# Routing of phase 2's first chunk moved into phase 1, and most weight groups turned inside that chunk

### What is the reference?

```python
x = x + xattn0(layernorm(x), ctx_512, Wq, Wk, Wv, Wo, bo)         # 16 heads of 64
x = x + ffn0(layernorm(x), Wg, routing_bias, W1, W2, W3, Ws1, Ws2, Ws3)
x = x + xattn1(layernorm(x), ctx_512, itok, proj_in, proj_out)    # 8 experts
x = x + ffn1(layernorm(x), w_gate, w_up, w_down)                  # quantised

def ffn0(x, ...):                       # 8 routed experts (top 4) and a shared one
    gate = x @ Wg.T + routing_bias
    mask = one_hot(top_k(gate, 4)).sum(-2)
    weights = softmax(where(mask > 0, gate, -inf)) * mask
    out = swiglu(x, Ws1, Ws2, Ws3)
    eo = [swiglu(x, W1[e], W2[e], W3[e]) for e in range(8)]
    return out + sum_e(eo[e] * weights[..., e])
```

### What does the change do?

The routing of chunk 0 becomes stages `e_norm`, `e_constants`, `e_turn`, `e_logits`, `e_compare`, `e_ties`, `e_ranks`, `e_turned` of the last chunk of phase 1, with a ring H on the score banks. Five of the 19 weight groups are turned ahead of chunk 0; the other 14 are turned one per unit, through one bank (ring L), in units 0 to 13 of chunk 0. In phase 1 both halves of the transposed scores take their float matmuls ahead of the bfloat16 matmuls that add the maxima. In phase 4 the scaling of the output and its addition move from the end of a chunk's body to behind the second "up" of the next body, and `factor` moves behind the "down" stages. The loads of the third block's two projections move from chunk 0 of phase 2 to the start of phase 1. The class Router and its buffers move ahead of phase 1, otherwise unchanged.

```diff
@@ phase 1, order of the last chunk
                         do("maxT", j + 1, a, 3 * j + 5, c)
+                        if not more:
+                            do(("e_norm", "e_constants", "e_turn")[j], 0, a, 11, c)
                     for g, heads in enumerate(((1, 3), (0, 5), (2, 7, 4))):
                         do("pv", 3, o, 9 + g, c)
...
+                        else:
+                            do(("e_logits", "e_compare", "e_ties")[g], 0, a, 11, c)
                     do("turn", 3, r, turned[3], c)
                     do("turn low", 3, r, turned[3], c)
+                    if not more:
+                        do("e_ranks", 0, a, 11, c)
...
                     else:
+                        do("e_turned", 0, a, 11, c)
                         do("back", 0, o, 13, c)
                         do("stats", 0, o, 13, c)
@@ phase 1, loads
+                        sp.dma_start(pin_n[:, :, :], p_in.rearrange("e (h p) i -> p (e h) i", p=P)).then_inc(s_w1, 16)
+                        sp.dma_start(pout_n[:, :, :], p_out.rearrange("e i d -> i e d")).then_inc(s_w1, 16)
@@ phase 1, TensorE
-                                    if i == 0:
-                                        A.wait_read(pe, c * AN + 3 * j + 2)
+                                A.wait_read(pe, c * AN + 3 * j + 2)
+                                for i in range(2):
+                                    to = T.bank(k + i)[:, :].rearrange("p (h q) -> p h q", h=4)
                                     for h in range(4):
                                         ins = pe.matmul(to[:, h, :], sel[:, 4 * i + h, :, :].rearrange("p a c -> p (a c)"),
...
+                            elif stage == "e_turn":
+                                A.wait_read(pe, n)
+                                pe.wait_ge(s_w0, 16 * W0_LOADS)
+                                pe.transpose(H.bank(0)[:, 0:ER], wgn[:, :], ident[0:ER, 0:ER]).then_inc(H.full, 1)
+                                pe.wait_ge(early.s_xn, 1)
+                                for q in range(CT):
+                                    ins = pe.transpose(H.bank(1)[:, q * P:(q + 1) * P], early.xn[:, q, :], ident[:, :])
+                                ins.then_inc(H.full, 1)
+                            elif stage == "e_logits":
+                                H.wait_free(pe, 3)
+                                for q in range(CT):
+                                    for m, x_ in enumerate((early.XH, early.XL)):
+                                        ins = pe.matmul(H.bank(0)[:, q * 2 * ER:(q + 1) * 2 * ER], x_[:, q * P:(q + 1) * P],
+                                                        wgT[:, :], start=(m == 0), stop=(m == 1))
+                                ins.then_inc(H.full, 1)
+                            elif stage == "e_turned":
+                                pe.wait_ge(gates.s_wtok, 1)
+                                for q in range(CT):
+                                    ins = pe.transpose(H.bank(1)[0:1 + ER, q * P:(q + 1) * P], gates.wtok[:, q, :], ident[:, :])
+                                ins.then_inc(H.full, 1)
@@ phase 1, VectorE
+                            elif stage == "e_logits":
+                                gates.logits(dve, me, H, 2)
+                            elif stage == "e_compare":
+                                gates.compare(dve, me)
+                            elif stage == "e_ties":
+                                gates.ties(dve, me)
+                            elif stage == "e_ranks":
+                                gates.ranks(dve, me, 0)
+                                gates.weigh(dve, me)
@@ phase 2
+            EARLY = 5
+            K = Ring(bank[0:5] + [bank[7]], sem(st, "turn_full"), sem(st, "turn_free"), sem(st, "turn_high"))
+            L = Ring(bank[7:8], sem(st, "turn_full_late"), sem(st, "turn_free_late"), sem(st, "turn_high_late"))
...
                     do("up", v, c, q)
+                    if first and EARLY + v < len(items):
+                        do("turnL", EARLY + v, c, q)
                     past_unit("split", v - 1)
                     past_unit("gate", v)
                     past_unit("down", v - LAG)
...
-                do("norm", 0, 0, 0)
-                turns(0, 5)
-                do("normT", 0, 0, 0)
-                turns(5, 7)
-                do("weights", 1, 0, 0)
-                turns(7, 10)
-                do("logits", 1, 0, 0)
-                for stage in ("compare", "ties", "ranks", "weigh"):
-                    do(stage, 0, 0, 0)
-                do("weightsT", 2, 0, 0)
-                turns(10, len(items))
+                turns(0, EARLY)
                 steps(0, 0, True, False, do)
@@ phase 4, order of a body
-                        if (stage, j) == ("up", 1) and downs:
-                            do("factor", 0, c - 1)
+                        if (stage, j) == ("up", 1) and adds:
+                            do("add", 0, c - 2)
+                    if downs:
+                        do("factor", 0, c - 1)
                     if more:
                         do("scales", 0, c + 1)
...
-                    if downs:
-                        do("add", 0, c - 1)
```

More of the change, by code:

```diff
@@ L159, in normalise, with __init__, constants, logits @@
             pool.tensor_tensor(xn[:, :, :], xn[:, :, :], dev[:, :, :].to_broadcast(wide), ALU.mult).then_inc(signal, 1)
+        pin_n = sb(top, "pin_n", [P, E1 * D1 // P, D])
+        pout_n = sb(top, "pout_n", [D, E1, D1])
+        class Router:
+            def __init__(self, st, wgT):
+                self.wgT = wgT
+                self.wtok = sb(st, "wtok", [P, CT, 1 + ER])
+                self.WT = [sb(st, f"WT{q}", [1 + ER, CW]) for q in range(2)]
+                self.lg, self.ex, self.w0 = (sb(st, n, [P, CT, ER]) for n in ("logits", "exps", "w_raw"))
+                self.mx, self.total = sb(st, "mx", [P, CT]), sb(st, "w_total", [P, CT])
+                self.gt, self.eq = (sb(st, n, [P, CT, ER, ER]) for n in ("gt", "eq"))
+                self.lower = sb(st, "lower", [P, ER, ER])
+                self.s_sub, self.s_exp, self.s_tri, self.s_wtok, self.s_wt = (
+                    sem(st, n) for n in ("s_sub", "s_exp", "s_tri", "w_ready", "w_turned"))
+            def constants(self, pool):
+                pool.memset(self.wtok[:, :, 0:1], 1.0).then_inc(self.s_tri, 1)
+                pool.memset(self.lower[:, :, :], 1.0).then_inc(self.s_tri, 1)
+                pool.wait_ge(self.s_tri, 2)
+                pool.affine_select(out=self.lower[:, :, :], in_=self.lower[:, :, :], compare_op=ALU.is_gt,
+                                   fill=0.0, base=0, pattern=[[1, ER], [-1, ER]],
+                                   channel_multiplier=0).then_inc(self.s_tri, 1)
+            def logits(self, dve, me, R, n):
+                lg, ex = self.lg, self.ex
+                got = R.bank(0)[:, 0:CT * 2 * ER].rearrange("p (t h e) -> p t h e", t=CT, h=2)
+                R.wait_full(dve, n)
+                me.done(dve.tensor_tensor(lg[:, :, :], got[:, :, 1, :],
+                                          rb_bc[:, :].rearrange("p (a e) -> p a e", a=1).to_broadcast([P, CT, ER]), ALU.add))
+                me.wait()
+                dve.tensor_tensor(lg[:, :, :], got[:, :, 0, :], lg[:, :, :], ALU.add).then_inc(R.free, 1)
+                R.wait_read(dve, n)
+                me.done(dve.tensor_reduce(self.mx[:, :], lg[:, :, :], AX.X, ALU.max))
+                me.wait()
+                dve.tensor_tensor(ex[:, :, :], lg[:, :, :], self.mx[:, :].rearrange("p (t a) -> p t a", a=1).to_broadcast([P, CT, ER]),
+                                  ALU.subtract).then_inc(self.s_sub, 1)
+            def compare(self, dve, me):
+                wide = [P, CT, ER, ER]
+                other = self.lg[:, :, :].rearrange("p t (a f) -> p t a f", a=1).to_broadcast(wide)
+                mine = self.lg[:, :, :].rearrange("p t (e a) -> p t e a", a=1).to_broadcast(wide)
+                me.done(dve.tensor_tensor(self.eq[:, :, :, :], other, mine, ALU.is_equal))
+                me.done(dve.tensor_tensor(self.gt[:, :, :, :], other, mine, ALU.is_gt))
+            def ties(self, dve, me):
+                dve.wait_ge(self.s_tri, 3)
+                me.wait()
+                me.done(dve.tensor_tensor(self.eq[:, :, :, :], self.eq[:, :, :, :],
+                                          self.lower[:, :, :].rearrange("p (a e) f -> p a e f", a=1).to_broadcast([P, CT, ER, ER]), ALU.mult))
+                me.wait()
+                me.done(dve.tensor_tensor(self.gt[:, :, :, :], self.gt[:, :, :, :], self.eq[:, :, :, :], ALU.add))
+            def ranks(self, dve, me, c):
+                me.wait()
+                me.done(dve.tensor_reduce(self.w0[:, :, :], self.gt[:, :, :, :], AX.X, ALU.add))
+                dve.wait_ge(self.s_exp, c + 1)
+                me.wait()
+                me.done(dve.scalar_tensor_tensor(self.w0[:, :, :], self.w0[:, :, :], float(TOPK), self.ex[:, :, :], ALU.is_lt, ALU.mult))
```

(131 more changed lines are left out.)

3 lines of the change are left out of this document (removed).

### What does the profiler show before the change?

One profiled execution on the slowest core, in us unless ns is written; L12 is line 12 of the kernel. 1 busy time (PEld: TensorE's weight loads), 2 busy tenths in 40 slices (PEclk: granted clock), 3 DMA queues, 4 the chain that ended last, 5 costly groups with the idle time before them and its releaser, 6 DMA issues. The chain is left out here.

```text
span 1145.6 us, 20740 instructions
## 1 busy us (share of the span) xinstructions
PE 1045.7 (91%) x6284; PEld 817.6 (71%) x6287; DVE 839.8 (73%) x1751; ACT 587.1 (51%) x1079; POOL 599.0 (52%) x530
## 2 busy tenths in 40 slices
PE   3899999999999699999999999999979999996675
PEld 3677777777777577878787787878768888884343
DVE  4566766776766467777676767777779999997886
ACT  2343343343343266566565555565555555554676
POOL 3531540540530245565656565655649999996432
PEclk9799999999999799999999999999989999998789
DMA  5520000000000053231222222223100000000001
GB/s 141 135 68 8 14 16 7 14 16 7 14 7 1 1 171 117 78 97 56 93 70 86 72 81 67 95 59 104 38 1 1 1 0 0 0 0 1 10 27 37
DMA packets 72421, 51.88 MB, mean 45 GB/s; under 512 B 38404, under 2 KB 57094, under 8 KB 72374
## 3 DMA queue, kind: packets, MB, share of 16 engines
q1 hardware_dynamic: 71110, 50.45, 15.3%
q10 hardware_dynamic: 1264, 0.85, 0.3%
HBM read 49.04 MB, written 2.24 MB: 45 GB/s over the span
## 5 line engine op out<-in xcount | busy, mean ns | idle before, releaser
L1025 POOL TENSOR_TENSOR act<-act,WB 128x512 f32<-128x512 f32 (+1 forms) x176 | 227.0, 1292 | 188.1 <-ACT act L987 188.0
L1059 DVE TENSOR_TENSOR HL<-bank,HH 128x512 fp32r<-128x512 f32 x192 | 132.6, 690 | 105.6 <-ACT HH L992 102.1
L992 ACT CAST HH<-bank 128x512 fp32r<-128x512 f32 x192 | 112.6, 586 | 109.4 <-DVE bank L1055 100.4
L636 POOL TENSOR_TENSOR QB<-QH,one 128x512 bf16<-128x512 f32 x64 | 64.9, 1041 | 190.8 <-ACT QH L594 190.6
L987 ACT ACTIVATE act<-bank 128x512 f32<-128x512 f32 x192 | 115.2, 600 | 61.3 <-PE bank L926 59.1
L1055 DVE TENSOR_TENSOR bank<-bank,act 128x512 f32<-128x512 f32 x192 | 132.7, 691 | 8.4 <-POOL act L1025 6.6
L1433 ACT ACTIVATE HH<-bank 128x512 fp32r<-128x512 f32 x128 | 76.7, 600 | 79.3 <-PE bank L1386 78.2
L1211 POOL TENSOR_TENSOR masked<-same,chl 128x512 fp32r<-128x512 f32 x64 | 84.1, 1315 | 17.2 <-DVE same L1202 17.2
L156 POOL TENSOR_TENSOR dev<-MV,half 128x4 f32<-128x4 f32 x32 | 34.4, 1076 | 97.7 <-POOLq L416 45.0
L1487 DVE SCALAR_TENSOR_TENSOR HL<-bank,HH 128x512 fp32r<-128x512 f32 x128 | 83.3, 679 | 2.2 <-ACT HH L1433 2.1
L1466 POOL TENSOR_TENSOR acc<-acc,part 128x512 f32<-128x512 f32 x56 | 78.7, 1405 | 6.0 <-DVE part L1495 4.4
(11 more groups left out here) (239 smaller groups left out, 2647.1 us busy)
## 6 DMA issues: line engine op xcount, KB each, us to landing
WB<-wmem SPq DMA_DIRECT2D x64, 256.0 KB, 3.2
WB<-wmem SPq DMA_DIRECT2D x32, 170.0 KB
X<-in_x SPq DMA_DIRECT2D x4, 512.0 KB, 10.3
st_t<-in_ctx SPq DMA_DIRECT2D x16, 128.0 KB, 2.8
st_v<-in_ctx SPq DMA_DIRECT2D x64, 32.0 KB, 2.2
nat<-in_L_ffn_W SPq DMA_DIRECT2D x4, 512.0 KB
nat<-in_itok_BxS2xS SPq DMA_DIRECT2D x16, 128.0 KB, 3.6
nat<-in_ctx SPq DMA_DIRECT2D x16, 128.0 KB, 7.6
```

Of the source, the lines that this page charges most:

```text
L992: act.copy(HH[0:m, v % HD, :], U2.bank(v)[0:m, :]).then_inc(s_hi, 1)
L1025: pool.tensor_tensor(act1[0:m, v % HD, :], act1[0:m, v % HD, :], WB[0:m, s % SLOTS, :], ALU.mult).then_inc(s_gated, 1)
L1059: dve.tensor_tensor(HL[0:m, v % HD, :], U2.bank(v)[0:m, :], raw(HH[0:m, v % HD, :]), ALU.subtract).then_inc(U2.free, 1)
```

### What were the times without the change?

| | |
|---|---|
| median of 3 runs | 1147.1 us (1144.82 to 1147.48) |
| profiled execution, its own time | 1147.34 us |
| span of the profiled execution | 1145.6 us |
| busy TensorE / VectorE / ScalarE / GpSimd | 1045.7 / 839.8 / 587.1 / 599.0 us |
| TensorE busy, 384 to 407 us (between phases 1 and 2) | 15.12 of 23 us, granted clock 0.74 |
| TensorE busy, 407 to 458 us (chunk 0 of phase 2) | 50.57 of 51 us, granted clock 1.00 |

### Faster or slower?

New time over old: 0.9951, so close to no change.

The changed kernel takes 1140.63 us (median of 5, 1139.2 to 1141.56), the kernel before beside it 1146.01 us: a ratio of 0.9951, interval 0.9938 to 0.9964. It is 5.4 us faster, where 10.6 were forecast.

What follows compares the result with a forecast made beforehand. TensorE was taken to bound most of chunk 0 of phase 2 but to starve between the phases. Gains of 7.1 (routing and turning), 2.5 (phase 4) and 1 (scores) sum to 10.6 us: 1136.5 us, range 1128 to 1143.5.

Steps and rivals of the forecast that it cites:

- the routing with the turning: Between phases 1 and 2 and in chunk 0: early routing and late turning of weight groups gain 7.1 us net.
- phase 4: Each chunk's first Silu: moving y's four scalings behind the second Silu saves 0.35 us in seven chunks, 2.5 us.
- the scores: Phase 1 score matmuls: reordering adds nothing itself; one float/bfloat16 switch less per tile may give 1 us.
- The gap between the phases: TensorE's 26.7 us before chunk 0 of phase 2: shrinks by 14.7 us, chunk 0 starting at about 392.3.
- The routing in phase 1's last chunk: End of phase 1: VectorE's routing steps and four transposes stand ahead of other work, costing 2.5 us.
- The 14 groups in chunk 0: Phase 2, chunk 0: 52 transposes return on saturated TensorE, costing 6.6 us, plus 1 us of stalls.
- The feared hand-over through one bank: Chunk 0 units: transpose, copy, subtraction in turn delay each 1.5 us, 21 us more, 1157 us; slower kernel given 0.06.
- The stall of 1 us: Chunk 0 of phase 2: 1 us added, as VectorE takes one more 0.69 us subtraction per unit.

### Why was the prediction right in sign and half wrong in size?

The kernel got 5.4 us faster (1146.01 to 1140.63, ratio 0.9951, interval 0.9938 to 0.9964) inside the range that was given, but not for the reason given. **The main cause is the new order of the score matmuls in phase 1.** With that alone the kernel before took 1138.77 us, 0.9932 of its time. With both new orders taken out, early routing and late turning alone took 1146.33 us, a ratio of 1.0003. With the old order of phase 4 put back the change took 1138.41 us, so the new one costs about 2 us. The three parts, -6.9, +0.7 and +2.2 us against the same kernel before or the change, add up to -4.0; the measured -5.4 lies within the spread of these medians. That the time fell inside the range is in part luck: the forecast had put the routing with the turning at 7.1 us of gain, phase 4 at 2.5 and the scores at 1, so a term that was about 6 us too small made up for two that were about 8 and 5 too large.

- *Scores, put at 1 us.* The mechanism, fewer switches between float and bfloat16 matmuls, was named, the size was not looked up. The trace of the kernel before had it: starts 0.21 and 0.23 us apart around a switch against 0.12 elsewhere, so two switches less are an estimated 0.2 us in each of 32 tiles, 6.4 us. In the two traces one tile got 0.29 us shorter (2.46 to 2.17 us from its first score matmul to the transposes behind it); over whole chunks it was 0.90 us for four tiles, 7.2 us in all, and the time fell by 6.9 us.
- *The gap between the phases, to shrink by 17.2 us from the end of phase 1.* Right: from the last copy of phase 1's output (aT) to the first "up" matmul of chunk 0, 28.0 us became 10.2.
- *The routing in phase 1's last chunk, put at 2.5 us.* With early routing and late turning alone phase 1 ended 3.4 us later, and with the score order too 4.6 us later than with the score order alone. Most of that was not its work: VectorE's routing steps held up the last softmax scalings, TensorE waited 2.05 us, and 13 output products behind it ran at the lower clock (granted clock 0.50 from 366 to 369 us), 0.43 us each. With the comparisons moved behind the chunk's last subtraction, and the logit matmuls behind its last value products, the kernel took 1137.33 us, 3.3 us less, and phase 1 ended 3.5 us earlier in the trace.
- *The 14 groups in chunk 0, put at 6.6 us of transposes and 1 us of stalls.* The transposes were sized well: a unit with a group takes 2.53 us (400.61 to 403.14 from group to group) in place of 2.1 (nine matmuls, 0.233 us apart), 6 us over 14. The feared hand-over through one bank, put at 1.5 us a unit, did not come. The stall of 1 us is the step that failed. Chunk 0 grew by 13.2 us, not 7.6, through something that the prediction did not look at: the DMA queue's wait for the last weight group, which came to stand 14 units into the chunk. Before, that wait was over before the chunk began; in the change it held the queue for 26.5 us, the routing weights of the last units landed behind other loads, and TensorE stood 4.85 us and was granted a lower clock behind it. With the routing weights' loads issued ahead of that wait, and all other loads of the chunk behind it, the kernel took 1132.23 us, 8.4 us less than the change; in the traces chunk 0 itself got 5.3 us shorter, to 67.3 us.
- *Phase 4, put at 2.5 us of gain, by moving the four scalings of the output y from ahead of a chunk's first Silu to behind its second.* The first Silu did come nearer to the conversion before it (1.21 us in place of 1.49), but the time did not follow: the scalings, 1.14 us, now stand between the second and the third Silu. They don't hold that Silu up in the chunk shown: they end at 1099.78, and ScalarE then stands idle 0.94 us until VectorE's products (pr) let the third Silu start. Where the time is given back stays open; only the cost of the order as a whole is shown.

What did the 17.8 us become, then? In the change 4.6 us went into phase 1's last chunk and 13.2 into chunk 0, and each of the two had a part that was no work: the runs that took it away gained 3.3 and 8.4 us, 3.5 and 5.3 of them inside those two stretches by the traces. The Trainium skill, "DMA: Bandwidth & Descriptors", section "Queues, rings and completion order", says that each DMA engine consumes the descriptors of a ring in order. No run here shows that order by itself. With the wait left where it was and only the other loads moved behind the weights, the kernel took 1134.77 us, part of the way to 1132.23. So the order of the loads and the late wait both cost, but how the loss divides between them stays open: the times give the order 5.9 of the 8.4 us, with intervals that overlap, while chunk 0 was as long in that trace (72.8 us, an estimated 1.8 of them from a granted clock of 0.78 over its first 8 us) as in the change (72.6).

### What carries over to other kernels?

When preparation is moved from in front of a loop into its first round, every wait that guarded its end moves with it: look for engines and queues, not only the busy ones, that waited for "the last of it", and for what is queued behind that wait. A small reordering that makes runs of matmuls of one kind longer can be worth more than the large move beside it; read the spacing of starts at each switch and multiply it by the number of tiles. And before work is put into the idle time of a latency-bound stretch, see which engine's last result ends that idle time, and put the new steps behind it.

### What did the runs show of the hardware?

- Between float and bfloat16 matmuls TensorE lost about 0.1 us at each switch: starts 0.21 to 0.23 us apart there against 0.12 inside a run of one kind. Whether the type or the change of shape (128 rows to 32) does it was not parted.
- Idle times of 2.05 and 0.97 us with 1.09 us of transposes between them were followed by 13 matmuls at half speed; in the version with later routing steps, with the 2.05 us gone and 0.96 us left, none were, nor in the kernel before, with 1.08 and 0.96 us. The granted clock over the slow ones was 0.50 (366 to 369 us), the lower of the two levels.
- An issue of a load took 4.46 us at the longest in the changed kernel, against a median of 0.36. It was 5.70 us where the loads behind the late wait went out in a row with no other load between, and 0.55 us where they went out one to three at a time as their buffers came free.
